# Routing of the last feed-forward moved into the wide attention ahead of it

## What was changed

`ffn3` as a block is gone. A class `Routing` works inside the last wide attention, on five groups of tiles. Its steps stand in each engine's program at fixed distances (1 to 6 tiles) behind the group's last tile; the last group comes after the last tile. The table has a region of 32 blocks per expert, so that a group's rows can be placed without the counts of later groups; the blanks are written during the first attention. Rows are sent unnormalised, with mean, 1/deviation, gate and owner beside them. In the slot loop VectorE normalises each row and, behind `down`, adds b2 and then gate and residual; GpSimd scatters the result straight into the output. The ring of slot buffers is 8 deep, not 4.

```diff
+CAPACITY = TOK // P
+MEAN, RSTD, GATE, OWNER, ROW = D, D + 1, D + 2, D + 3, D + 4
+BLOCKS = E3 * CAPACITY + 8
+ROUTED = ((0, 8), (8, 16), (16, 22), (22, 27), (27, 32))
+RING = 8
 def wide_attention(k, tag, load_next, out=None):
@@ sync
+            if rt is None:
+                blank_rows(sp, k)            # 8 DMAs of blanks to the table
+            else:
+                rt.sync(sp)
@@ tensor, turn(t)
+                if due(t, 3) is not None:
+                    pe.wait_ge(rt.rowsT_ready, due(t, 3) + 1)
+                if due(t, 4) is not None:
+                    pe.wait_ge(rt.score_ready, due(t, 4) + 1)
+                if due(t, 5) is not None:
+                    pe.wait_ge(rt.counts_read, due(t, 5) + 1)
@@ tensor, tile t, ahead of values(t + 1)
+                if due(t, 2) is not None:
+                    rt.turn_tensor(pe, due(t, 2))            # a transpose per tile
+                if due(t, 3) is not None:
+                    rt.score_tensor(pe, due(t, 3), spare_bank(t))
+                if due(t, 4) is not None:
+                    rt.count_tensor(pe, due(t, 4))           # two matmuls of 64 columns
@@ scalar, tile t
+                if due(t, 1) is not None:
+                    rt.root_scalar(act, due(t, 1))           # Sqrt
+                if due(t, 2) is not None:
+                    rt.copy_scalar(act, due(t, 2))
+                if due(t, 4) is not None:
+                    rt.exp_scalar(act, due(t, 4))
@@ vector, tile t, behind copy_odd(t - 1), ahead of total(t + 1)
+                if due(t, 1) is not None:
+                    rt.moments_vector(dve, link, due(t, 1))  # 7 short operations
+                if due(t, 2) is not None:
+                    rt.normalise_vector(dve, link, due(t, 2))
+                if due(t, 4) is not None:
+                    rt.choose_vector(dve, link, due(t, 4))   # 7 or 8
+                if due(t, 5) is not None:
+                    rt.place_vector(dve, link, due(t, 5))    # 10
@@ gpsimd, tile t
+                for lag in (5, 6):
+                    g = due(t, lag)
+                    if g is not None:
+                        for u in range(*ROUTED[g])[(lag - 5) * 4:(lag - 4) * 4]:
+                            rt.send_gpsimd(pool, u, g)       # indirect DMA of one tile
...
+class Routing:
...
+    def sync(self, sp):
...
+        for j in range(SLOTS):
+            block = sp.value_load(self.slots_index[0:1, 1, j:j + 1], min_val=0, max_val=BLOCKS - 1)
+            after(sp, self.sent_out[j % RING], j // RING * 16)
+            sp.dma_start(self.rows[j % RING], by_block[:, bass.ds(block, 1), :].rearrange(
+                "p a d -> p (a d)")).then_inc(self.rows_in[j % RING], 16)
...
+    def tensor(self, pe):
...
+        def turn_row(j):
+            pe.wait_ge(self.xs_ready, j + 1)
+            after(pe, self.xsT_ready, j - 1)
+            pe.transpose((k.r6, k.r7)[j % 2][:, 0:P], self.xs[j % 2], k.ident[:, :]).then_inc(self.row_turned, 1)
...
+        for j in range(SLOTS):
+            if j + 3 < SLOTS:
+                turn_row(j + 3)
+            if j + 2 < SLOTS:
+                up(j + 2)
+            down(j)
...
+    def vector(self, dve, link):
...
+        def normalise_row(j):
+            row = self.rows[j % RING]
+            dve.wait_ge(self.rows_in[j % RING], (j // RING + 1) * 16)
+            after(dve, self.row_turned, j - 1)
+            dve.tensor_scalar(self.xs[j % 2], row[:, 0:D], row[:, MEAN:MEAN + 1], row[:, RSTD:RSTD + 1],
+                              ALU.subtract, ALU.mult).then_inc(self.xs_ready, 1)
...
+        def finish(j):
+            e = self.expert_of(dve, j)
+            row, result = self.rows[j % RING], self.result[j % 4]
+            dve.wait_ge(self.down_done, j + 1)
+            if j >= 4:
+                dve.wait_ge(self.sent_out[(j - 4) % RING], ((j - 4) // RING + 1) * 16)
+            dve.tensor_tensor(result, k.ps[2][:, j % 2, 0:D],
+                              self.b2[:, bass.ds(e, 1), :].rearrange("p a d -> p (a d)"), ALU.add).then_inc(
+                                  self.y_ready, 1)
+            dve.wait_ge(self.y_ready, j + 1)
+            dve.scalar_tensor_tensor(result, result, row[:, GATE:GATE + 1], row[:, 0:D], ALU.mult,
+                                     ALU.add).then_inc(self.result_ready, 1)
...
+        for j in range(SLOTS):
+            if j + 3 < SLOTS:
+                normalise_row(j + 3)
+            if j + 2 < SLOTS:
+                bias(j + 2)
+            finish(j)
...
+    def gpsimd(self, pool):
+        def send_back(j):
+            pool.wait_ge(self.result_ready, j + 1)
+            to = bass.IndirectOffsetOnAxis(ap=self.rows[j % RING][:, OWNER:ROW].bitcast(I32), axis=0)
+            pool.indirect_dma_start(self.out, to, self.result[j % 4], None, bounds_check=TOK - 1,
+                                    oob_is_err=False).then_inc(self.sent_out[j % RING], 16)
...
-def ffn3(k, out):
...
```

More of the change, by code:

```diff
@@ L30 @@
 LN_EPS = 1e-5
+ROUND = 1.5 * 2.0 ** 23
 class Signals:
@@ L80, in __init__ @@
         self.ones = sb("ones", [P, P])
+        self.blank = None
+        self.table = nc.dram_tensor("expert_rows", [BLOCKS * P, ROW], F32, kind="Internal").ap()
         self.even_words, self.odd_words = 4096 + 256, 8704 + 256
@@ L90, in __init__ @@
         self.loads = {"even": 0, "odd": 0}
+        self.blank_ready = ctx.enter_context(nc.semaphore("blank_ready"))
+        self.table_blank = ctx.enter_context(nc.semaphore("table_blank"))
     def load(self, eng, side, out, in_):
@@ L165, in normalise, with linked, link, spread @@
                              k.rstd[:, bass.ds(t, 1)], ALU.subtract, ALU.mult)
+def linked(eng, sem):
+    count = [0]
+    def link(ins):
+        count[0] += 1
+        ins.then_inc(sem, 1)
+        eng.wait_ge(sem, count[0])
+    return link
+def spread(ap, n):
+    return ap.rearrange("p (a o) -> p a o", o=1).to_broadcast([ap.shape[0], ap.shape[1], n])
 class Attention:
@@ L260, in load_wide, with ffn3_weights @@
         k.load(sp, "even", bo, d[f"{pre}bo"].partition_broadcast(P))
-def wide_attention(k, tag, load_next):
+E3, F3 = 8, 512
+CAPACITY = TOK // P
+MEAN, RSTD, GATE, OWNER, ROW = D, D + 1, D + 2, D + 3, D + 4
+SLOTS = 40
+BLOCKS = E3 * CAPACITY + 8
+ROUTED = ((0, 8), (8, 16), (16, 22), (22, 27), (27, 32))
+WIDE = 8
+RING = 8
+I32 = mybir.dt.int32
+def ffn3_weights(k):
+    w = k.odd
+    return (w[:, 0:4096].rearrange("p (e f) -> p e f", e=E3),
+            w[:, 4096:8192].rearrange("p (e c n) -> p e c n", e=E3, c=4),
+            w[:, 8192:8200], w[:, 8200:8208])
@@ new lines, in load_ffn3, with blank_rows @@
+def load_ffn3(sp, k):
+    w1, w2, wr, br = ffn3_weights(k)
+    d = k.dram
+    k.load(sp, "odd", wr, d["L3_ffn_Wr"])
+    with k.nc.allow_non_contiguous_dma(reason="a short bias, the same on every partition"):
+        k.load(sp, "odd", br, d["L3_ffn_br"].partition_broadcast(P))
+    k.load(sp, "odd", w1, d["L3_ffn_W1"].rearrange("e d f -> d e f"))
+    for e in range(E3):
+        k.load(sp, "odd", w2[:, e, :, :], d["L3_ffn_W2"][e].rearrange("(c p) n -> p c n", p=P))
+def blank_rows(sp, k):
+    table = k.table.rearrange("(j p) d -> p j d", p=P)
+    sp.wait_ge(k.blank_ready, 2)
+    for e in range(E3):
+        n = BLOCKS // E3
+        sp.dma_start(table[:, e * n:(e + 1) * n, :],
+                     k.blank[:, :].rearrange("p (a d) -> p a d", a=1).to_broadcast([P, n, ROW])).then_inc(
+                         k.table_blank, 16)
+    sp.wait_ge(k.table_blank, 16 * E3)
@@ L265, in wide_attention @@
+def wide_attention(k, tag, load_next, out=None):
     nc = k.nc
@@ L270, in wide_attention, with due, spare_bank @@
         ring = (k.r6[:, :], k.r7[:, :])
+        rt = None if out is None else Routing(k, ctx, a, out)
+        def due(t, lag):
+            return None if rt is None else rt.due(t, lag)
         block = ctx.enter_context(nc.Block())
+        def spare_bank(t):
+            return 1 - (t + 5) // 2 % 2
         def side(t):
@@ L404, in _ @@
                     turn_xn((t + 5) // 2)
+                if due(t, 2) is not None:
+                    pe.wait_ge(a.probT_ready, t + 1)
+                    rt.turn_tensor(pe, due(t, 2))
+                if due(t, 3) is not None:
+                    pe.wait_ge(a.probT_ready, t + 1)
+                    rt.score_tensor(pe, due(t, 3), spare_bank(t))
+                if due(t, 4) is not None:
+                    pe.wait_ge(a.probT_ready, t + 1)
+                    rt.count_tensor(pe, due(t, 4))
                 if t + 1 < TILES:
@@ L415, in _ @@
             project(TILES - 1)
+            if rt is not None:
+                rt.tensor(pe)
         @block.scalar
@@ L466, in _ @@
                     copy_xnT((t + 5) // 2)
+                if due(t, 2) is not None:
+                    rt.copy_scalar(act, due(t, 2))
+                if due(t, 4) is not None:
+                    rt.exp_scalar(act, due(t, 4))
             copy_even(TILES - 1)
+            if rt is not None:
```

(276 more changed lines are left out.)

317 lines of the change are left out of this document (added).

## The program it belongs to

```python
x = x + _L3_xattn_ref(_layernorm(x), ctx_768, Wq, Wk, Wv, Wo, bo)   # 16 heads of 64
x = x + _L3_ffn_ref(_layernorm(x), W1, b1, W2, b2, Wr, br)

def _L3_ffn_ref(x, W1, b1, W2, b2, Wr, br):      # D 128, F 512, E 8 experts, one per token
    logits = x @ Wr + br
    idx = argmax(logits); gates = softmax(logits)[idx]
    for ei in range(8):
        y = gelu(xf @ W1[ei] + b1[ei]) @ W2[ei] + b2[ei]
        out = out + y * (gates * (idx == ei))[:, None]
```

## Baseline

| what | us |
|---|---|
| time, median of 3 runs (1915.59 to 1921.40) | 1916.81 |
| the profiled execution's own time | 1917.91 |
| its span in the trace | 1916.2 |
| TensorE busy in the span | 1554.9 (81%) |
| VectorE busy | 1200.8 (63%) |
| ScalarE busy | 778.5 (41%) |
| GpSimd busy | 399.6 (21%) |

### Profiler output for the unedited kernel

One profiled execution on the slowest core, in us unless ns is written; L12 is line 12 of the kernel. 1 busy time (PEld: TensorE's weight loads), 2 busy tenths in 40 slices (PEclk: granted clock), 3 DMA queues, 4 the chain that ended last, 5 costly groups with the idle time before them and its releaser, 6 DMA issues. The chain is left out here.

```text
span 1916.2 us, 47327 instructions
## 1 busy us (share of the span) xinstructions
PE 1554.9 (81%) x19231; PEld 1189.2 (62%) x19231; DVE 1200.8 (63%) x2575; ACT 778.5 (41%) x1278; POOL 399.6 (21%) x433
## 2 busy tenths in 40 slices
PE   5899999888357668889668996999689999994195
PEld 4677777643226358567535774888667777773195
DVE  3566666634776963679876886777646666665054
ACT  3444444331463734145411554222244444442063
POOL 0121221200013220222124220000212122222653
PEclk9999999989559769789879998999899999997598
DMA  9000000000000000010001000000020000004124
GB/s 207 2 2 2 3 2 2 3 22 0 13 1 1 1 7 1 1 38 3 2 3 41 2 2 1 1 0 0 12 78 3 2 3 2 3 2 67 54 66 126
DMA packets 58296, 37.38 MB, mean 20 GB/s; under 512 B 15762, under 2 KB 54900, under 8 KB 58100
## 3 DMA queue, kind: packets, MB, share of 16 engines
q1 hardware_dynamic: 55796, 29.82, 6.8%
q0 software_dynamic: 2304, 4.74, 0.7%
HBM read 25.08 MB, written 9.47 MB: 18 GB/s over the span
## 5 line engine op out<-in xcount | busy, mean ns | idle before, releaser
L293 PE MATMUL bank<-ctxT,even 96*128 96x256 f32 x512 | 126.2, 393 | 24.4 <-PEq L48 24.4
L811 PE MATMUL bank<-l2f_xnT,odd 128*128 (+1 forms) x512 | 132.9, 383 | 0.6 <-DVEq L2639 0.6
L310 PE MATMUL bank<-even,ctxT 96*64 96x512 f32 x512 | 124.0, 605 | 0.6 <-ACT l0x_q L421 0.3
L544 POOL TENSOR_TENSOR l0x_prob<-l0x_prob,l0x_share 128x1024 f32<-128x1024 f32 x32 | 60.9, 1904 | 296.7 <-DVE l0x_share L494 296.7
L293 PEld LDWEIGHTS bank<-ctxT,even 96*128 96x128 f32 x512 | 96.1, 198 | 37.7 <-issue 24.8
L544 POOL TENSOR_TENSOR l3x_prob<-l3x_prob,l3x_share 128x1024 f32<-128x1024 f32 x32 | 60.8, 1900 | 272.2 <-DVE l3x_share L494 272.2
L838 ACT ACTIVATE l2f_silu<-bank 128x256 f32<-128x256 f32 x128 | 49.0, 383 | 128.7 <-PE bank L811 128.7
L811 PEld LDWEIGHTS bank<-l2f_xnT,odd 128*128 128x128 f32 x512 | 88.3, 193 | 7.6 <-DVEq L2639 0.8
L826 PEld LDWEIGHTS bank<-odd,l2f_hidden 128*128 128x128 f32 x512 | 76.0, 193 | 19.3 <-DVE l2f_hidden L857 12.0
L826 PE MATMUL bank<-odd,l2f_hidden 128*128 128x128 f32 x512 | 80.3, 280 | 7.8 <-DVE l2f_hidden L857 7.7
L490 DVE TENSOR_REDUCE l0x_total<-l0x_prob 128x16 f32<-128x1024 f32 x32 | 39.0, 1220 | 67.3 <-ACT l0x_prob L430 67.3
(11 more groups left out here) (428 smaller groups left out, 3948.7 us busy)
## 6 DMA issues: line engine op xcount, KB each, us to landing
odd<-in_L_ffn_w SPq DMA_DIRECT2D x2, 1408.0 KB, 8.9
expert_rows<-l3f_blank SPq DMA_DIRECT2D x1, 2580.0 KB, 16.3
l3f_rows<-expert_rows SPq DMA_DIRECT2D x40, 64.5 KB, 1.9
odd<-in_L_ffn_W SPq DMA_DIRECT2D x10, 256.0 KB, 5.5
x<-in_x SPq DMA_DIRECT2D x4, 512.0 KB, 8.4
odd<-in_L_ffn_W SPq DMA_DIRECT2D x1, 2048.0 KB, 9.4
l3f_blank<-expert_results SPq DMA_DIRECT2D x4, 512.0 KB, 6.0
out_x<-x SPq DMA_DIRECT2D x4, 512.0 KB, 3.5
```

Of the source, the lines that this page charges most:

```text
L293: last = pe.matmul(ring[bank][:, e * GT:(e + 1) * GT], wk[:, p * P:(p + 1) * P], k.ctxT[0:C, g * GT:(g + 1) * GT], start=True, stop=True)
L310: last = pe.matmul(ring[b][r * SEQ:(r + 1) * SEQ, :], k.ctxT[0:C, at:at + SEQ], w[:, :, r, :], start=True, stop=True)
L544: pool.tensor_tensor(a.prob[u % 3][:, :, :], a.prob[u % 3][:, :, :], spread(a.share[u % 2][:, :], SEQ), ALU.mult).then_inc(a.prob_ready, 1)
L811: last = pe.matmul(out, self.up[:, e, c * P:(c + 1) * P], moving, start=True, stop=True)
```

## On the chip

The kernel needs nearly the same time, 0.5% more.

The changed kernel takes 1925.83 us (median of 20 executions, 1916.76 to 1934.26), the kernel before 1915.88 us beside it (20 executions). The ratio is 1.005, 95% interval 1.0037 to 1.0062: slower by half a per cent, about 10 us. The forecast was 1911 us, faster.

What follows compares the result with a forecast made beforehand. The prediction took the last feed-forward as 179 us of serial stages, and the changed loop as paced by a cycle through VectorE. Its terms, -50 - 14 + 16 + 43 = -5 us, gave 1911 us, range 1882 to 1950.

Steps and rivals of the forecast that it cites:

- routing and scatter shrink from 75 to 25 us: Ahead of the slot loop: only the last five tiles remain behind the attention, 25 us in place of 75, -50 us.
- the end shrinks by 14 us: After the loop: one send and its landing, about 4 us in place of 18.5 for gathering and storing.
- TensorE, full in the last attention, has to take the groups' matmuls on top: Last attention: transposes, scores and counts of four groups, some 4 us each with small stalls and ScalarE table reloads, +16 us.
- the turn of slot j+4 stands behind the finish of slot j: Slot loop: normalisation of j+4 waits for finish(j), which waits for down(j), closing a cycle; 3.2 to 3.3 us a slot.
- The term that was too small: Slot loop: the closed cycle through VectorE makes it about 128 us with its start instead of 85.1, +43 us.
- The strongest way to slower that was named: Slot loop: starts at clock 0.50, never reaches full; about 5 us a slot, loop 200 us, whole 1980 us; slower overall 0.36.

## Afterwards

### Why the prediction was wrong

The main cause of the measured outcome: what the change gained around the slot loop (40 slots of 128 rows of one expert), 65 us in the trace (53.6 ahead of it, 11.3 behind it), was nearly all taken back by a cycle that it closed inside the loop, +52.4 us, and by the routing's matmuls in the last attention, +9.5 us. The blanks, the empty rows that the table in device memory is filled with first, cost +8.7 us in the first attention and tipped the sum to slower. With VectorE's normalisation moved ahead of the finish of the slot before, and nothing else, the kernel took 1882.76 us in place of 1925.83, ratio 0.98 to the kernel before. With a third of the blanks and nothing else it took 1915.86 us, no longer to be told from the kernel before (0.9967 to 1.0004).

**The steps that held.** That routing and scatter shrink from 75 to 25 us: the stage is 25.7 us. That the end shrinks by 14 us: it did by 11.3. That TensorE, full in the last attention, has to take the groups' matmuls on top: right, forecast 16 us, measured 9.5. TensorE's waits there did not grow; the stalls and table reloads that the 16 us allowed for did not reach it. That the turn of slot j+4 stands behind the finish of slot j: right, and shown by moving the normalisation alone.

**The step that failed.** The forecast listed what the change adds in the last attention and in the loop, and gave the blanks, written during the first attention, no price. They grow from 2,580 to 17,424 KB, since every expert has room for all tokens. It is easy to take them as free: nothing waits for them, and the queue that sends them has nothing else to do. But TensorE stood 4.58 and 2.00 us in the midst of independent matmuls, without a semaphore to wait for, and the eight transposes after the longer stop took 1.97 us and not 1.09; in the 5 us after it the mean granted clock was 0.66, so TensorE spent part of them at the lower of its two levels, 1.2 GHz. Two tiles of the first attention took 16.2 and 14.0 us; the same two took 10.9 and 10.2 before. The longer stop is at the same instruction in every trace: 0.18 us before the change, 0.18 and 0.19 in the two runs with a third of the blanks, 0.74 with all of them sent piece by piece, 4.58 and, in the run with the loop's order mended, 4.03 with all at once.

The likely reason is that TensorE's next block of instructions queues behind the blanks; the trace has a queue for instructions, 8 packets of together 0.13 MB from 30 to 120 us. The packet next to the stop starts 1.17 us ahead of the stopped group of matmuls before the change, 1.15 us ahead of it with a third of the blanks, and 2.87 us behind its start in the changed kernel, 4.0 us later in the program. TensorE goes on 2.3 to 2.9 us after this start in all six traces, and at the second stop 2.55 us after the start of another one. The trace shows neither which engine a packet is for nor when it was asked for, so the reading is inferred from the starts and the lengths, not measured. The Trainium skill, Runtime: NRT & Kernel Launch, Instruction fetch mechanics, says that each engine's sequencer fetches its instructions by a DMA queue of its own in blocks of 16 KiB, at a cost that is mostly hidden. The packets here have that size, and 0.18 us agrees; with full DMA engines the 4.58 us do not, and there the measurement decides. The Trainium skill, DMA: Bandwidth & Descriptors, Queues, rings and completion order, says that a DMA engine serves its queues in turn, packet by packet; no run here shows the turns.

**The term that was too small**, a miss as large as the blanks. The loop was put at 128 us in place of 85.1, +43; it took 135.4 us in place of 83.0, +52.4 (the 85.1 had 2.1 us ahead of the first turn in it). The pace was forecast at 3.2 to 3.3 us a slot and is 3.38: the operations of VectorE are 0.29, 0.35 and 0.34 us and not three of 0.29, and from the turn to the end of `down` it is 2.22 us and not 2.06. The rest lies in the ends: from the loop's first turn to the steady pace about 6 us, and a last send that follows only after two more operations and a wait. Without luck the forecast would have been further off: the matmuls in the last attention cost 6.5 us less than the 16 it gave them, and ahead of the loop 3.6 us more were gained than the 50.

**The strongest way to slower that was named**, a loop stuck at half clock, did not come: the granted clock was 0.60 before the loop, 0.69 over its first 6 us and then 1.00, with TensorE busy 65% of the time.

**What stays open.** The profiled execution lost 4.6 us, the medians 10 us: the one trace is of an execution 2.0 us above the median of the kernel before, the other of one 3.3 us below that of the changed kernel. Where these 5 us lie no trace shows; the stretch between the two wide attentions alone took 1036.0 to 1042.3 us in the traces of the changed kernel and its four variants. The changed kernel was not run again beside the four experiments; by ratios to the kernel before, its losses would be 48 us for the order, 12 for the blanks, and 57 for both, the same within the intervals. Whether the 8-deep ring is worth anything was not tried.

### What to carry to other kernels

When an engine gets new operations in a software pipeline, follow the order of each engine's program around one slot: an operation on the next slot's input, put behind the finish of this slot, closes a cycle that no busy share shows, and moving it one place up was worth 43 us here. Price background DMA too, even where nothing waits for it: send it in pieces, each after the landing of the last, or send less. A gain of 65 us measured by stages can vanish in other stages, one of them, the first attention, far from where the work was moved, so make the table of all stages before the sum.
